# Two mixture-of-experts layers over 2,048 tokens: routing weights by DMA, weights split in an earlier layer, routing in halves

### What is the reference?

```
logits = x @ gate_weight.T;  scores = sigmoid(logits);  sc = scores + gate_bias      # 32 experts
group_scores = sum of the two best sc in each of 4 groups; the 2 best groups stay
topidx = the 6 best sc of those groups
tw = scores[topidx];  tw = tw / (tw.sum() + 1e-20) * 0.2                             # weight of an expert
eo = (silu(x @ w_gate[e]) * (x @ w_up[e])) @ w_down[e]                               # 32 experts of width 64
+ one shared expert of width 64, without a weight
+ 0.1 * the anchor expert (16 of width 32) of the token's best expert's pair
```

### What was edited?

Three things are changed, all in the text below.

1. The split of the token weights into high and low parts is made once, in la. A class `TokenWeights` lays out gate, up and down weights in 9 pieces of 128 x 896. In la, SP loads a piece, POOL rounds it and subtracts (two instructions), and SP stores both parts to DRAM. lf and lh load the parts ready made; their POOL has only L1570's work left.
2. The weights of the chosen experts are not spread by a matmul. Float32 stack (40 rows: 32 experts, 8 anchor pairs) is transposed, copied, stored to a DRAM scratch, and read back by SP for every unit with a weight: one DMA per expert row, which repeats a row of 512 float32 over 64 partitions (2 DMAs per tile), or 32 partitions for anchors (4 DMAs), into a ring of 4 slots.
3. Routing is made for 8 groups of 128 tokens at a time. The first half comes ahead of the loop; the second half is a generator, of which DVE runs one step after each of the first units.

With these go: early tiles taken in turn with the others (six late, one early), silu written in place in PSUM, three gate and three up banks, ring 4 and lag 3, the low part of x read from PSUM, 14 idle matmuls before the transposes of the head, and ACT making the copy of the router's weights.

```diff
@@ class TokenWeights @@
+    TILES_OF_PIECE = 7
+    PIECE = TILES_OF_PIECE * P
+    PIECES = 9
+        self.high = [nc.dram_tensor(f"token_{w}_high", [P, 3 * self.PIECE], F32) for w in ("gate", "up", "down")]
+        self.low = [nc.dram_tensor(f"token_{w}_low", [P, 3 * self.PIECE], F32) for w in ("gate", "up", "down")]
@@ layer_attention, sync @@
+            def load_piece(i):
+                if i >= 2:
+                    sp.wait_ge(piece_split, i - 1)
+                for place, source in weights.pieces[i]:
+                    sp.dma_start(place(split_raw[:, i % 2, :]), source).then_inc(piece_loaded[i % 2], 16)
+            def store_piece(i):
+                which, at = weights.place(i)
+                sp.wait_ge(piece_split, i + 1)
+                sp.dma_start(weights.high[which][:, at], split_high[:, i % 2, :].bitcast(F32)).then_inc(piece_stored[i % 2], 16)
+                sp.dma_start(weights.low[which][:, at], split_low[:, i % 2, :].bitcast(F32)).then_inc(piece_stored[i % 2], 16)
...
+                if g == 1:
+                    load_piece(0)
+                    load_piece(1)
+                if g >= 2:
+                    for i in (range(0, 4) if g == 2 else range(4, PIECES)):
+                        store_piece(i)
+                        if i + 2 < PIECES:
+                            load_piece(i + 2)
@@ layer_attention, gpsimd @@
+            def split_piece(i):
...
+                pool.wait_ge(piece_loaded[i % 2], 16 * (loads_before(i) + len(weights.pieces[i])))
+                if i >= 2:
+                    pool.wait_ge(piece_stored[i % 2], 32 * (i // 2))
+                pool.tensor_copy(high, raw).then_inc(piece_high, 1)
+                pool.wait_ge(piece_high, i + 1)
+                pool.tensor_tensor(low, raw, high.bitcast(F32), ALU.subtract).then_inc(piece_split, 1)
...
+                if 5 <= n < 5 + PIECES:
+                    pool.wait_ge(v1_ready, n - 1)
+                    split_piece(n - 5)
@@ layer_moe_tokens @@
-    STK = 3 * E + L
-    RING, LAG = 3, 2
+    STK = E + L
+    GB, RING, LAG, WR = 3, 4, 3, 4
+    ORDER = [t for i in range(EARLY) for t in (*range(i * LATE // EARLY, (i + 1) * LATE // EARLY), LATE + i)]
+        SECOND_TURNS = {TILES + 9: 2, TILES + 12: 3}
+        SECOND_DUE = TILES + 8
@@ sync: loads of early parts, gb, late parts in two halves, down parts; then @@
+            store(0)
+            store(1)
+            for u in range(U):
+                c, s, t = place_of(u)
+                if u == 2 * TILES - WR:
+                    store(2)
+                    store(3)
...
+                if n >= WR:
+                    sp.wait_ge(gated_ready, n - WR + 1)
+                first, rows = (t * P // I, P // I) if t < ET else (E + (t - ET) * P // AI, P // AI)
+                for i in range(rows):
+                    row = bass.AP(scratch, (first + i) * B * T + c * T, [[0, P // rows], [1, T]])
+                    sp.dma_start(weight[i * P // rows:(i + 1) * P // rows, n % WR, :], row).then_inc(loaded_weight[n % WR], 16)
@@ scalar @@
-                    act.activation(silu[:, v % 2, :], k.bank[v % 2][:, :], ACT.Silu).then_inc(silu_ready, 1)
+                act.activation(k.bank[v % GB][:], k.bank[v % GB][:], ACT.Silu).then_inc(silu_ready, 1)
@@ vector @@
-                dve.tensor_tensor(x_low[:, xg], k.xnT[:, xg], x_high[:, xg].bitcast(F32), ALU.subtract).then_inc(x_low_ready, 1)
+                dve.tensor_tensor(x_low[:, xg], k.bank[g][:], x_high[:, xg].bitcast(F32), ALU.subtract).then_inc(x_low_ready, 1)
+            for _ in route(0):
+                pass
+            second = route(1)
...
-                    dve.scalar_tensor_tensor(gated[:, n % 2, :], sl, 1.0 if t < ET else ALPHA, up, ALU.mult, ALU.mult).then_inc(gated_ready, 1)
-                    dve.wait_ge(spread_done, n + 1)
-                    dve.tensor_tensor(hidden[:, u % RING, :], gated[:, n % 2, :], k.bank[4 + n % 2][:, :], ALU.mult).then_inc(hidden_ready, 1)
+                    dve.wait_ge(loaded_weight[n % WR], 16 * rows_up_to[n])
+                    dve.scalar_tensor_tensor(gated[:, n % 2, :], sl, 1.0 if t < ET else ALPHA, weight[:, n % WR, :], ALU.mult, ALU.mult)\
+                       .then_inc(gated_ready, 1)
...
+                dve.tensor_tensor(hidden[:, u % RING, :], sl, up, ALU.mult).then_inc(hidden_ready, 1)
+                if u < SECOND_DUE:
+                    next(second, None)
@@ tensor @@
+            k.idle_products(pe, 14, 4)
-                if t < TILES - 1:
-                    n = spreads(u)
-                    if n >= 2:
-                        pe.wait_ge(hidden_ready, tile_of_spread(n - 2) + 1)
-                    pe.matmul(k.bank[4 + n % 2][:], spread[0:STK, t * P:(t + 1) * P], stackT[:, c * T:(c + 1) * T], start=True, stop=True)\
-                        .then_inc(spread_done, 1)
```

479 lines of the change are left out of this document (272 added, 207 removed).

### What did one profiled run look like?

The page is one execution under the profiler, slowest core; times in us unless marked ns, Lnnn a source line. Parts: engine busy times, 40 slices in busy tenths (PEclk is TensorE's granted clock), DMA queues, the critical chain, the costliest instruction groups (busy, mean ns, idle before and its releaser), DMA issues. The chain is left out here.

```text
span 1807.4 us, 26498 instructions
## 1 busy us (share of the span) xinstructions
PE 1441.0 (80%) x9238; PEld 953.1 (53%) x9238; DVE 1232.8 (68%) x2834; ACT 727.1 (40%) x1218; POOL 751.0 (42%) x928
## 2 busy tenths in 40 slices
PE   4899999849965499785898886699974784669997
PEld 2333333428843278634665655476752583547775
DVE  5777777375567745667998997766667636876665
ACT  2277777511121212365443423344435111244443
POOL 3821220037510286003665656355561330635555
PEclk9599999969988699887999996799997797579999
DMA  1220100001100001100000003100000000310000
GB/s 52 64 80 19 59 2 1 25 0 36 35 11 23 2 24 37 27 1 0 1 1 1 1 1 61 30 1 1 0 7 1 0 1 1 61 30 1 1 1 24
DMA packets 39333, 32.70 MB, mean 18 GB/s; under 512 B 13856, under 2 KB 33392, under 8 KB 39216
## 3 DMA queue, kind: packets, MB, share of 16 engines
q1 hardware_dynamic: 39216, 31.21, 6.6%
HBM read 29.99 MB, written 1.21 MB: 17 GB/s over the span
## 5 line engine op out<-in xcount | busy, mean ns | idle before, releaser
L434 DVE CUSTOM_DVE_ANT_1 la_neg<-bank,la_table 128x512 f32<-128x512 f32 x256 | 166.5, 688 | 45.8 <-PE bank L525 45.2
L1712 DVE SCALAR_TENSOR_TENSOR xn<-xn,bank 128x512 f32<-128x512 f32 x144 | 99.0, 687 | 140.0 <-PE bank L1727 139.2
L1362 PEld LDWEIGHTS bank<-le_diag,le_dtxT 128*128 128x128 f32 x1024 | 126.3, 191 | 80.5 <-issue 59.1
L1362 PE MATMUL bank<-le_diag,le_dtxT 128*128 128x128 f32 x1024 | 141.8, 282 | 25.4 <-DVE le_h L1280 21.2
L1280 DVE TENSOR_TENSOR_SCAN le_h<-le_keep,bank 128x512 f32<-128x512 f32 x128 | 155.2, 1213 | 3.8 <-PE bank L1362 3.8
L1611 ACT ACTIVATE xn<-bank 128x512 f32<-128x512 f32 x144 | 86.1, 598 | 167.3 <-PE bank L1727 166.8
L1570 POOL TENSOR_TENSOR lf_h_low<-lf_wu,lf_h_high 128x512 fp32r<-128x512 f32 x84 | 109.2, 1301 | 90.4 <-ACT lf_h_high L1596 90.4
L1570 POOL TENSOR_TENSOR lh_h_low<-lh_wu,lh_h_high 128x512 fp32r<-128x512 f32 x84 | 109.3, 1301 | 90.3 <-ACT lh_h_high L1596 90.3
L1218 ACT ACTIVATE le_keep<-le_dt,le_A 128x512 f32<-128x512 f32 x128 | 92.1, 722 | 133.1 <-DVE le_h L1280 133.1
L361 ACT ACTIVATE la_probT<-bank 128x512 f32<-128x512 f32 x256 | 135.6, 605 | 13.4 <-PE bank L544 11.4
L1133 POOL TENSOR_TENSOR le_hc<-le_hc 128x512 f32<-128x512 f32 x64 | 81.0, 1266 | 101.7 <-DVE le_hc L1289 97.9
(11 more groups left out here) (603 smaller groups left out, 3726.6 us busy)
## 6 DMA issues: line engine op xcount, KB each, us to landing
la_table<-la_scratch SPq DMA_DIRECT2D x4, 1792.0 KB, 7.1
la_bias_parts<-la_scratch_parts SPq DMA_DIRECT2D x12, 248.0 KB, 6.2
lb_w1s<-in_L_ffn_w_dram SPq DMA_DIRECT2D x8, 256.0 KB, 2.7
lb_w2s<-in_L_ffn_w_dram SPq DMA_DIRECT2D x8, 256.0 KB, 3.3
ld_w1s<-in_L_ffn_w_dram SPq DMA_DIRECT2D x8, 256.0 KB, 2.8
ld_w2s<-in_L_ffn_w_dram SPq DMA_DIRECT2D x8, 256.0 KB, 3.1
out_dram<-x SPq DMA_DIRECT2D x1, 1024.0 KB, 5.1
le_win<-in_L_attn_a_w_in_dram SPq DMA_DIRECT2D x1, 256.0 KB, 2.6
```

What stands on the lines that cost most here:

```text
L434: dve.tensor_tensor_reduce(out=neg[:, u % 2, :].rearrange("p (c i) -> p c i", i=P), in0=k.bank[u % RING1][:].rearrange("p (c i) -> p c i", ...
L1362: last = pe.matmul(k.bank[4 + q % 2][:, j * P:(j + 1) * P], dtxT[:, (g * G2 + bb) * TPB + j, c, :], diag[:, d % DIAGS, j, :], start=True, ...
L1712: dve.scalar_tensor_tensor(gated[:, n % 2, :], sl, 1.0 if t < ET else ALPHA, up, ALU.mult, ALU.mult).then_inc(gated_ready, 1)
```

### How long did it take before?

| | us |
|---|---|
| median of 3 runs | 1809.97 (1806.4 to 1813.23) |
| the profiled execution | 1810.92 |
| its span, first to last instruction | 1807.4 |
| lf | 1094.2 to 1347.9 |
| lh | 1548.2 to 1801.9 |

### What was predicted before the run?

PE was taken to bound the loop and DVE the head. Gains of 24.9 + 20.3 = 45.2 us per token layer, twice 90.4, less 1.5 for la, gave 88.9 off 1807.4: span 1718.5, median forecast 1721 us, range 1698 to 1758.

### Faster or slower?

Run time went down by 4.6%.

| | before | after |
|---|---|---|
| median of the runs | 1808.24 us | 1725.11 us |
| lowest, highest | 1806.4, 1813.23 | 1724.02, 1726.85 |
| span of the profiled execution | 1807.4 us | 1723.1 us |

The ratio is 0.9537, with a 95% interval of 0.9514 to 0.956. The forecast was 1721, its range 1698 to 1758. The spans differ by 84.3 us. lf, from VectorE's first instruction to that of lg, went from 253.7 to 209.6 us. lh gave 42.7, the layers ahead of lf took 3.0 more, and lg 0.5 less. The stack of weights has 48 rows (32 experts and 16 anchors; the store is of 96 KB), not the 40 given with the change.

The account below looks back on a forecast made before the run.

Parts of the forecast that it names:

- Head: Start of each token layer: first gated product comes at 39.5 us instead of 64.4, gain 24.9 us.
- POOL's leaving: Head: without POOL's splits and masks, normalising, copies and logits end at 15.6 us instead of 25.1, gain 9.5 us.
- Routing 14.4 predicted: Head: routing of the first half, free of POOL and mostly halved, takes 14.4 us against 32.9 for the whole.
- the chain behind them: Head, after early units: transposes, copies, store, first tile's two row DMAs and landing take 7.2 us.
- Loop: Loop of each token layer: 166.7 us instead of 187.0, gain 20.3 us.
- The spread matmul: Loop: removing its 80 matmuls of 0.229 us saves 18.3 us of PE.
- VectorE's shortage in the second routing: Loop's first 22 units: a group of seven takes DVE 15.1 us against PE's 13.0, losing 6.6 us.
- la, +1.5 predicted: Attention layer: POOL's added splits fit its idle time; 1.5 us for collisions with DVE's small copies, bounds 0 and 27.
- A: Rival, loop: POOL holds DVE in the second half of routing, 15 us per layer, 1751 us; chance 0.14.
- B: Rival, heads or la: late down loads cost up to 15 us per head, or la 27; about 1745 us; chance 0.13.
- C: Rival, loop: row DMAs set the pace, 1.5 us each, 76 us per layer more, about 1960 us; chance 0.05.
- D: Rival: first gated product at 36 us and second half of routing hidden, 10 us per layer, 1701 us; chance 0.11.

Follow-up runs that it names:

- e8: Changed kernel's file with the token layers of before, loading weights split once in the attention layer; 1782.9 us.
- e11: Changed kernel with 20 instead of 14 idle products ahead of the head's transposes, and 16 more before the loop's first weighted product; 1726.0 us.
- e5: Changed kernel with one useless 512-column bf16 product ahead of each late unit's gate product, putting back the spread matmul's time; 1755.6 us.
- e6: Changed kernel with plain tile order, 18 late tiles and then the three early ones in each chunk; 1743.4 us.
- e1: Changed kernel without routing of the second half of tokens, whose weights are a copy of the first half's; 1712.0 us.
- e2: Changed kernel with second-half routing steps taken only in the five late units of each seven, with later turns and stores; 1723.4 us.
- e10: e2 plus, in la, the first two stores and loads of each later batch of weight pieces issued ahead of SP's wait; 1723.7 us.
- e14: Changed kernel with an unused 384-column DMA added to each row DMA of two-expert tiles, reading 64 different weight rows; 1800.0 us.
- e9: Changed kernel with both halves routed ahead of the loop, one after the other, second-half turns and stores left in place; 1721.7 us.

### Why was the prediction right, step by step?

*Head, 39.5 us predicted, 38.3 and 41.0 measured.* POOL's leaving: score ready at 15.6 predicted, 14.6 and 16.2 measured. Routing 14.4 predicted, 14.5 measured; its first part is shown by e8, where the stalls behind POOL go and nothing else changes in the routing. The rule of the Trainium skill on two SBUF inputs (SBUF — State Buffer, Who interferes with whom) agrees with 0.29 against 2.66 us. But the prediction says that an instruction with a single SBUF input is never held, and its own rows speak against this: normalising has one such input besides its scalars and takes 9.51 us beside POOL, 7.75 beside less of POOL (e8) and 4.20 without. The exemption is shown here only for products with a PSUM input (0.687 us beside POOL). Early units ended at 29.9 and 33.1 for 32.3. Two errors in part cancel in lf: these end 2.4 us earlier, and the chain behind them took 8.4 us for 7.2, as a row DMA of 128 KB lands in 3.0 us (median of 128; the first two took 3.0 and 3.5) and not in 2.0. I had no row for one repeated 64 times. In lh the clock falls in the logits, behind transposes with gaps, which I had only as a bound for the early units. By the fourteen heads counted under e11 the first down product moves by up to 6.4 us with that clock alone, so that the head came within 1.5 us of the forecast is in part luck.

*Loop, 166.7 predicted, 169.0 and 167.5 measured.* The spread matmul: 18.3 predicted; e5 finds 0.235 us for each and PE as the bound. Even units without bubbles at their ends: the steady chunk takes 39.9 us, and without the interleaving 42.2 (e6). VectorE's shortage in the second routing: 6.6 predicted. From the first gated product to that of unit 22 there are 47.5 us, just what 22/7 x 15.1 gives. What I missed is that the shortage shows once more at the accumulator's copy in ScalarE's queue at the chunk's end, with 2.5 us of wait, and in lf 1.4 of lower clock behind it: one of the signs of being wrong that the prediction names, a fall of the clock in the loop, came true there. e1 puts the whole at 6.0 to 8.7, and e2 shows that spreading the steps over more units does not mend it.

*la, +1.5 predicted, +2.2 between the two profiles.* This difference proves little, as lb's start varies by 7.5 us among the runs with the same la. The stretch of 245.6 us read under e10 proves more. The term was put down to collisions with VectorE's small copies, and in that stretch, with seven of the nine splits, these cost nothing. The two late loads, of which the prediction says that they still fit, did not: POOL waited 5.04 and 5.51 us for them, and they cost 2.6. The size was about right for the wrong reason.

*Sum.* Predicted 88.9 us, measured 84.3 between the two profiles and 83.1 between the medians. Nearly all of the 4.6 are 2.3 and 0.8 for the loops, 1.5 for lh's head less 1.2 for lf's, and 3.0 for la to le instead of 1.5, less 0.5 in lg. What is left for la to le and for lg is no more than executions differ by.

*Rivals.* A (POOL holds the steps in the loop): in the changed kernel two steps meet POOL, L1788's with 1.38 instead of 0.29 us and L1789's with 1.51 instead of 0.42. That is 2.2 us a layer, not 15, though the prediction had named a step of over 1 us as a sign of being wrong. That the others miss POOL hangs on their place, as e2 shows. B: the loads ran at 410 to 420 GB/s, and the last was down at 1123.4, 26.2 us into lf. C was put at a threshold of 1.10 us per DMA against a price of 1.5; e14 gives 0.64 per issue, and from the chunk of 39.9 us the point is 0.83. Right in kind, and nearer than the 0.05 suggests. D's first half came true in part (38.3 in lf), its second not.

One reason behind the change, which the prediction leaves unsaid, is wrong: that routing in halves gains by sending the second half into the loop. e9 has the same time without it. What the change brought, by the runs: about 27 us from splitting ahead (e8), 25 to 30 from the spread matmul's removal (e5), some 18 from the order of units (e6). These were measured from two sides and need not add up. What is left, some 8 to 13 us, was not run by itself; routing only half the tokens ahead of the loop, the masks that POOL no longer builds beside the normalising, the idle matmuls and the low part of x from PSUM are in it.

### What carries over to other kernels?

When an engine's wait for a transfer appears at the end of a head, move into it what the loop would otherwise carry: 14.4 us of routing cost about 4 there, at the same clock, and 6 to 9 in the loop. Before relying on a DMA queue's reserve, hold its issues and its bytes each against what was seen when saturated (here 0.64 us an issue and 152 GB/s); the share of busy DMA engines says too little. Work that an engine short of time must do is not made cheaper by spreading it. It can become dearer, where the steps then meet another engine's: 21.6 us instead of 18.9 in e2.

### What did the hardware show that I had not expected?

- DMA share is not proportional to bytes: 0.46 at 133 GB/s, 0.97 at 152 when all reads repeat rows, 0.60 at 171 when nearly half read distinct rows. Packets of 1.5 and 2 KB are mixed alike in the last two, and they differ only in the source of the added transfers, so it is the source and not the packets; why is open.
- One DMA with two rows outermost in its source: 54 GB/s, 2.4 of 16 engines.
- PE's clock fell to its lower level in the logits after transposes with gaps of 0.37 us (lh, e1's lf), and not where the transposes stood without gaps (lf); 32 small products then took 5.50 instead of 3.66 us. The same gaps stood behind 20 products in e11's lh and behind 14 in e2's lf, and the logits took 3.66 us in both, so the gaps alone are not the condition.
- A product of two SBUF inputs of 512 columns took 1.67 us beside POOL and 0.69 with one of them in PSUM. By this difference, keeping the early tiles' up part in SBUF costs an estimated microsecond for each early unit in a loop bound by VectorE; this wasn't tried otherwise.
